# Another event releases the first four loads of a constant in the set-up of an eight-core layer kernel

**Profiler page.** How to read it: one execution, slowest core, us unless ns; L and a number is a source line. 1 busy time by engine, 2 the same in 40 slices (tenths; PEclk the granted TensorE clock), 3 DMA queues, 4 the chain that set the end, 5 groups by cost and what they waited for, 6 DMA issues and landing times.

```text
span 2950.3 us, 28941 instructions; the slowest of 8 cores (2935.9 to 2950.3 us)
## 1 busy us (share of the span) xinstructions
PE 2231.8 (76%) x10264; PEld 1014.5 (34%) x10264; DVE 903.9 (31%) x1316; ACT 669.6 (23%) x923; POOL 274.2 (9%) x421
## 2 busy tenths in 40 slices
PE   1333336538979888897979797979797988889795
PEld 0111115213434334343434343434343433334342
DVE  4777642111041322213140404040404132322313
ACT  3443310002130403030312122221313030403030
POOL 1000020000101010100110100101010101010101
PEclk8555556767989898898989898989898989889897
DMA  5654643460222222323232323232232222232222
GB/s 180 193 192 148 209 128 99 126 195 1 93 79 93 79 93 79 112 74 108 79 107 79 119 68 114 73 98 91 81 93 79 93 79 93 79 96 88 81 79 93
DMA packets 77179, 305.62 MB, mean 104 GB/s; under 512 B 7794, under 2 KB 7866, under 8 KB 73998
## 3 DMA queue, kind: packets, MB, share of 16 engines
q0 software_dynamic: 56752, 207.49, 22.4%
q1 hardware_dynamic: 20288, 96.28, 10.1%
HBM read 261.74 MB, written 41.99 MB: 103 GB/s over the span
## 4 chain that ended last, share of the span: by engine, by line
PE 70%; DVE 15%; DMA 7%; issue 5%; DVEq 2%; ACT 1%; POOL 0%; ACTq 0%; POOLq 0%; SPq 0%
PE K L120 70%; DVE out_part L120 4%; DVE pre_buf L120 3%; DVE xn_fm L120 3%; DVE negm_c L120 2%; DMA mbuf<-mconst 2%; DVEq L120 1%; DMA s2t_scr<-s2stage 1%; DMA smallbuf<-opw 1%; DVE alpha2c L120 1%; DVE s1T L120 1%; ACT g_all L120 1%; DMA w2buf_b<-w 1%; ACT L120 0%; DVEq L91 0%
## 5 line engine op out<-in xcount | busy, mean ns | idle before, releaser
L120 PE MATMUL K<-xn_fm,s1T 128*128 128x512 bf16 x4096 | 922.6, 389 | 3.9 <-ACT g_all L120 3.7
L120 PE MATMUL K<-s2r,g_all 128*128 128x512 bf16 x4096 | 886.8, 379 | 17.8 <-ACT g_all L120 17.4
L120 PEld LDWEIGHTS K<-xn_fm,s1T 128*128 128x128 bf16 x4096 | 407.1, 100 | 518.5 <-issue 61.7
L120 PEld LDWEIGHTS K<-s2r,g_all 128*128 128x128 bf16 x4096 | 399.5, 98 | 505.0 <-issue 25.9
L120 ACT ACTIVATE g_all<-K,b_c,alpha_c 128x512 bf16<-128x512 f32 x512 | 397.3, 777 | 465.1 <-PE K L120 464.7
L120 DVE SCALAR_TENSOR_TENSOR out_part<-K,alpha_rep 128x512 f32<-128x512 f32 x128 | 82.2, 684 | 926.5 <-PE K L120 926.5
L120 ACT ACTIVATE sqscr<-pre_buf 128x1024 f32<-128x1024 f32 x64 | 67.7, 1057 | 1099.2 <-DVE pre_buf L120 1099.2
L113 POOL DMA_DIRECT2D s2r<-s2t_scr x256 | 182.5, 713 | 1372.2 <-PE K L120 1326.2
L120 DVE TENSOR_SCALAR xn_tmb<-x_ring,negm_c,rstd_c 128x1024 bf16<-128x1024 f32 x64 | 50.4, 808 | 809.9 <-PE K L120 724.6
L120 PE MATMUL K<-xn_fm,pa_b 128*1 128x512 bf16 x128 | 57.5, 602 | 156.4 <-DVE pa_b L120 156.4
L120 PE MATMUL K<-eyeb_s,xn_tmb 128*128 128x128 bf16 x512 | 65.5, 308 | 118.8 <-DVE xn_fm L120 118.8
(11 more groups left out here) (162 smaller groups left out, 976.4 us busy)
## 6 DMA issues: line engine op xcount, KB each, us to landing
s2r<-s2t_scr POOLq DMA_DIRECT2D x256, 512.0 KB, 3.9
x_ring<-x SPq DMA_DIRECT2D x32, 2048.0 KB
out<-out_part POOLq DMA_DIRECT2D x64, 512.0 KB, 4.0
w1buf<-w POOLq DMA_DIRECT2D x32, 512.0 KB, 5.1
w2buf_a<-w SPq DMA_DIRECT2D x4, 2048.0 KB
w2buf_b<-w SPq DMA_DIRECT2D x4, 2048.0 KB
s2t_scr<-s2stage POOLq DMA_DIRECT2D x8, 1024.0 KB, 6.6
mbuf<-mconst SPq DMA_DIRECT2D x8, 1008.0 KB
```

The costliest lines, as they stand in the source:

```text
L120: return Emitter._Inst(em, getattr(em.handle, op)(*a, **kw))
```

**Old kernel.**

| | before |
|---|---|
| time, median of 2 | 2948.67 us (2947.53 to 2949.81) |
| profiled execution, its time | 2951.84 us |
| its span, slowest core (3) | 2950.3 us |
| spans of the 8 cores | 2935.9 to 2950.3 us |
| granted TensorE clock, 8 cores | 0.838 to 0.846 |
| TensorE busy | 2231.8 us (76%) |
| VectorE busy | 903.9 us (31%) |
| ScalarE busy | 669.6 us (23%) |
| chain that ended last | PE 70%, DVE 15%, DMA 7%, issue 5% |
| DMA mbuf<-mconst in that chain | 2% |

**Computes.**

```python
xn = _layernorm(x, axis=-1)                       # x is 16 x 4096 x 1024
x = x + _L0_attn_ref(xn, ...) + _L0_ffn_ref(xn, ...)

# in _L0_attn_ref, with x for xn:
h_mean = jnp.mean(x, axis=1)
params = h_mean @ omega_proj_w.T + omega_proj_b   # 16 x 2016
omega = jnp.zeros((B, 64, 64)).at[:, TRIU_R, TRIU_C].set(params)
omega = omega - jnp.swapaxes(omega, -1, -2)
G = I + omega + 0.5 * omega2 + 1.0 / 6.0 * omega3 # omega2, omega3: matrix powers
x_rotated = jnp.einsum('bld,bde->ble', x[:, :, :64], G)
lie_out = x_rotated @ omega_out_w.T + omega_out_b
out = x + omega_mix * lie_out + vq_mix * vq_contribution  # a codebook row per batch
return _rmsnorm(out, norm_w)

# in _L0_ffn_ref, bw = mean(|w|) * sign(w):
h = gelu(x @ bw1.T + b1)                          # 1024 -> 4096
out = h @ bw2.T + b2                              # 4096 -> 1024
```

**Patch.** The first four loads of `mconst`, two on GpSimd's queue and two on SyncE's, wait for the last matmul of `par_3` in place of the cast `parT_ev`. TensorE's own wait for `parT_ev` ahead of the first matmul with `paramsT` stays.

```diff
             if kc >= 4:
                 q.wait(f"om_kc_{kc-4}")
             else:
-                q.wait("parT_ev")
+                q.wait("par_3")
             q.dma_start(out=mbuf[:, 4096 * (kc % 4): 4096 * (kc % 4) + 4096],
                         in_=mconst_h[NPK * kc: NPK * (kc + 1), :]).inc(
                 "g", 16, f"ld_m_{kc}")
```

**Predicted.** The prediction took transfer of a 16 MB constant, which begins to move only once its four slots are released, as the bound; 2948.7 - 4.9 gave 2943.8 us, predicted as 2944 us, range 2937 to 2952.

**Effect.** Run time stayed within half a per cent, down by 0.13%.

| | before | after |
|---|---|---|
| time, median | 2951.85 us (34 runs) | 2948.22 us (35 runs) |
| ratio to before | | 0.9987, 95% interval 0.9981 to 0.9993 |
| profiled execution, its time | 2951.84 us | 2946.04 us |
| its span, slowest core | 2950.3 us (core 3) | 2944.4 us (core 5) |
| spans of the 8 cores | 2935.9 to 2950.3 us | 2930.3 to 2944.4 us |

The kernel became faster by 0.13%: 0.0013 x 2951.85 = 3.8 us, with an interval of 2.1 to 5.6 us. The medians go over all runs and the ratio leaves disturbed ones out. The single core with the longest span is not a good witness for so small a difference: the cores of one execution lie 14 us apart, and the slowest was core 3 before and core 5 after.

What follows compares the result with a forecast made beforehand.

Steps and rivals of the forecast that it cites:

- What bounds the kernel at the change: Skew-matrix build: TensorE waits for a 16 MB constant in sixteen loads, the first 15.78 us; DMA engines 0.01 busy before.
- What the change takes out: Ahead of the first loads: slots released at 546.90 us, not 551.82, taking out 4.92 us of copy, transposes and cast.
- That all of it lies on the path: At the first loads: TensorE's work ends at 551.6, first landing about 563, so 4.92 us count in full.
- The sum: Whole kernel: 2948.7 - 4.9 = 2943.8 us, -0.17%.
- The way to a slower time: Long matmul stage: its starting phase brings a clock 0.005 below 0.838, adding about 12 us, to about 2956 us.

**Why the prediction was right, and where its sizes differ.**

**What bounds the kernel at the change.** The prediction said: transfer of a 16 MB constant, which TensorE waits for, while the DMA engines are idle in the stretch ahead. This was right. With half the bytes, in as many loads and packets and with the same number and shape of matmuls, the kernel took 2924.07 us against 2951.65, and the stage (the sixteen loads of the constant and the matmuls on them) ended 29.5 us earlier.

**What the change takes out.** The prediction said: 4.92 us, from the end of the last matmul on `opwT_full` (the matrix in whose memory the loads land) to the end of the cast to `paramsT`; this time now lies under the first transfer. The traces show the loads issued 4.93 us earlier in the mean of the cores (5.68 us after the start of that matmul in the kernel before, 0.75 us in the changed one), and the small transposes running while the DMA engines are 0.49 busy.

**That all of it lies on the path.** Right: there is no slack. With all four loads issued 21.2 us later than before, the stage ended 21.65 us later and the kernel took 20.7 us more (15.9 to 25.4). The prediction left it open whether the issue of the first chunk or the bytes matter. It is the bytes of the first four loads, and they act through the first chunk, for which TensorE waits. With only the second chunk's load early, and the one TensorE waits for issued as late as before, TensorE's first matmul on the constant came 3.57 us earlier, the stage ended 4.08 us earlier, and the ratio was 0.9990 (0.9980 to 0.9999). With the first and third chunk issued 21 us late, and the second and fourth on time, the kernel took 13.0 us more (8.9 to 17.4) and the stage ended 13.9 us later, where with all four late it was 20.7 and 21.65. From that first matmul to its end the stage took 70.8 to 71.7 us in all five kernels with the full constant. No run lets the first chunk land early without moving other bytes, so the two are not taken apart further.

**The sum.** The prediction took 4.9 us off the first runs' 2948.7 us and came to 2943.8. Measured are 2948.22 us, inside the range of 2937 to 2952. Two sizes differ. The larger difference is in the start: the kernel before has a median of 2951.85 us over 34 runs, 3.2 us above the two runs that the forecast started from. The other is the gain itself, 3.8 us (2.1 to 5.6) where 4.9 were forecast, which the interval still holds. In the traces the stage ends 3.74 us earlier: of the 4.93 us, 1.05 are lost between the first issue and the first matmul on the constant (15.29 us before, 16.34 after, and 15.35 with all four loads late). Whether this is a price of the earlier issue isn't settled. That stretch was 14.5 to 16.6 us long on the single cores before and 15.0 to 18.1 after, in one execution each, and no run isolates it.

**The way to a slower time.** It was a lower granted clock in the main loop, by another phase of its start. It did not come: the granted clock of the eight cores was 0.838 to 0.846 before and 0.843 to 0.847 after. The main loop, from its first to its last cast, took 2108.4 us before and 2108.1 after, and also 2107.5 us when the loads were late and it started some 21 us later.

**The main cause.** The kernel is 0.13% faster because a transfer that bounds its stage starts 4.93 us earlier, on DMA engines that were idle (share 0.01). TensorE's first matmul on the constant comes 3.88 us earlier for it and the end of the stage 3.74 us, and nothing behind it has slack in which that could vanish. The wait sat on the queue of the issuing engine, and that alone decided when the bytes began to move. The Trainium skill, DMA: Bandwidth & Descriptors, section "Anatomy of one DMA — SWDGE (gpsimd) path", says the same: a DMA engine does not itself wait on a semaphore, the wait is kept by the issuing sequencer ahead of dispatch. The trace agrees: the first issue came 0.75 us after the start of the last matmul that reads the memory under the loads on SyncE, and 1.31 us after it on GpSimd.

**What to carry to other kernels.**

A load into a reused buffer needs to wait only for the last read of what lies there, not for the result that its own consumer needs; the consumer can keep that wait for itself. To size such a change, look at the stage that follows: if it starts by waiting for bytes, the gain is at most the idle DMA time that gets filled, and here one early chunk did about as much as four (4.08 and 3.74 us, one execution each, which does not rank them). And look at the bytes themselves: the wait was worth 3.8 us, while half the constant's traffic, in a run that computes other matrices, was worth 28.9.

**What the runs showed of the hardware.**

How long a load takes depends on what else is in flight. In the kernel with GpSimd's two loads late, SyncE's two loads were alone on core 3 from 551 to 560 us, and GpSimd's two from 572 to 581. The DMA queues of these two windows (queue, kind: packets, MB, share of 16 engines):

```profile
q1 hardware_dynamic: 280, 2.06, 60.4%
...
q0 software_dynamic: 212, 1.59, 78.0%
```

Busy time by stretch on the same core (last three columns: granted clock, DMA share, GB/s):

```profile
554.00:560.00 6.00, 0.00 (x0) 0.00 (x0) 5.63 (x6) 0.00 (x0) 0.00 (x0) 0.50 0.70 294
574.00:580.00 6.00, 0.00 (x0) 0.00 (x0) 0.00 (x0) 0.00 (x0) 0.05 (x1) 0.50 1.00 228
```

SyncE's loads moved 294 GB/s at a share of 0.70, GpSimd's 228 GB/s at a share of 1.00. Per engine time the difference is larger: 2.06 MB in 0.604 x 9 = 5.4 us of all engines would be 379 GB/s, 1.59 MB in 0.78 x 9 = 7.0 us are 226 GB/s. The 379 GB/s are no rate that the loads reached as a whole: by the packet records, 14 packets were in flight for 4.8 of the 6.5 us of SyncE's loads, and 16 or 17 for 6.1 of the 7.4 us of GpSimd's in the window. This suggests that SyncE's loads ran on fewer of the engines, each of them faster. It is the same on all eight cores: SyncE's two loads took 6.4 to 8.0 us from the first to the last packet, mostly with 14 in flight, and GpSimd's 9.4 to 9.8 us, the last part beside other loads. With both queues in flight the rate was 219 to 254 GB/s at a share of 0.90 to 0.96. The chunks have the same shape and size, so the way they were issued may matter, but other cores were in other stages of their work in the two windows, and no run separates the two. The Trainium skill, HBM Reference, section "Specifications (TRN2)", gives about 358 GB/s for a core whose neighbour also streams. In this stage, with all eight cores at work, the trace shows about a third less, and the sum has to go by the trace.

The number of loads in flight showed in the first landing: 15.78 us with four issued together, 12.34 us when one of them had gone ahead, 7.37 us when two had, on one core each. In the means of the eight cores, from GpSimd's first issue to the first matmul on the constant, it was 14.74, 11.07 and 7.56 us.
